# Adjacency converts issued further ahead and shared with a second engine, `u` stored through a TensorE transpose, and a shorter row epilogue

## The edit

- **Converts.** A unit is now counted across the two blocks of a pair in turn (even block, odd block, even block, ...), is loaded in that order, and is converted 14 units ahead of its use. Every fourth unit, always one of an even block, is converted by ScalarE as `sign(0.5 - x)` in int8; the join of such a unit masks the bit with one instruction that also does the OR. The first 14 units are converted before layer 0 begins.
- **`u`.** TensorE transposes `u` to rows, VectorE copies them out of PSUM, and ScalarE's queue stores rows of 128 floats (512 bytes), in two batches for each layer.
- **Epilogue.** Pairs of VectorE instructions become one `scalar_tensor_tensor` or two-scalar `tensor_scalar` for each 64-wide tile; the three steps on GpSimd and the two that make `H` move to VectorE (`H` in one instruction, with its factor 0.2 put into the copy of the transposed `h`). Layer 0 has 9 steps in place of 12, the others 8 in place of 9.
- **Order.** The epilogue starts and ends earlier within the following block; ScalarE copies the transposed `h` at the end of that block in place of the start of the next.

The core of the diff:

```diff
@@ -68,19 +68,21 @@
 QC = EARLY + 1
 URING = 2
 Q_AT, EXP_AT, PRODUCT_AT, HIGH_AT, REST_AT, MID_AT, LOW_AT = 5, 7, 1, 2, 4, 5, 7
-TAKE_AT = 1
...
-SPREAD_FROM, NEXT_H_AT = 3 * 2 + 0, 3 * 6 + 0
-PE_TURN_AT, PE_PROJ_AT = 6, 7
-ELU_AT = 6
-POOL_STEPS = (4, 8, 11)
-POOL_AT = (3, 4, 5)
+TAKE_AT = 0
+AHEAD = 14
+ACT_LATE = 2
...
+SPREAD_FROM, NEXT_H_AT = 3 * 1 + 2, 3 * 5 + 1
+PE_TURN_AT, PE_PROJ_AT = 5, 6
+ELU_AT = 5
+FACTOR_AT = 5
+U_BLOCKS = (1, 6, 6)
 PE_LAST = (0, 1, 5, 6)
-ACT_TURN_AT, ACT_PROJ_AT, ACT_FETCH_AT = 0, 1, 4
+ACT_TURN_AT, ACT_PROJ_AT, ACT_FETCH_AT = 7, 0, 4
...
+        def group_of(i):
+
+            return i // 16, i % 2, i % 16 // 2
+
+        def by_act(i):
+            return i % 4 == 2
...
+        def u_batch(layer, n):
+
+            first = U_BLOCKS[layer] * BT
+            return slice(0, first) if n == 0 else slice(first, T)
+
+        def u_batches(layer, b):
+            return 2 * layer + (1 if b < U_BLOCKS[layer] else 2)
...
-            def load(pair, u):
-                for g in range(NG):
-                    G = (2 * pair + u) * NG + g
-                    if not (isinstance(pair, int) and G < STAGES):
-                        sp.wait_ge(stage_read, G - STAGES + 1)
-                    sp.dma_start(stage(g % STAGES), adj[bass.ds(G, 1), :, :].rearrange("o p w -> (o p) w")
-                                 ).then_inc(adj_in[g % STAGES], 16)
-
-            blocks(load)
+            for i in range(NB * NG):
+                pair, u, g = group_of(i)
+                if i >= STAGES:
+                    wait_converted(sp, i - STAGES)
+                sp.dma_start(stage(i % STAGES), adj[(2 * pair + u) * NG + g]).then_inc(adj_in[i % STAGES], 16)
...
+            def turn_u(layer, n):
+
+                t = u_batch(layer, n)
+                pe.transpose(bank(n if layer else 1, 3)[0:t.stop - t.start, 0:P], vu[:, t, 1], ident[:, :]).then_inc(u_turned, 1)
...
                     pe.wait_ge(prep_copied, 2)
                 else:
                     project(-1, (b - 1) // 2, (b - 1) % 2)
+                if b == 2:
+                    pe.wait_ge(vu_ready, 1)
...
+                            if g == 4 and layer < 2:
+                                pe.wait_ge(vu_ready, epi(layer, 2, 1) + 1)
+                                pe.wait_ge(row_step, rows_done(layer, 6, 1))
+                                turn_u(layer + 1, 0)
...
                         if first and not u:
+                            if g == 1:
+                                pe.wait_ge(vu_ready, epi(layer, 0, 0))
+                                if not layer:
+                                    pe.wait_ge(u_copied, 1)
+                                turn_u(layer, 1)
...
-                        if layer == 0 and g in POOL_AT and not (first and not u):
-                            row_step_of_pool(POOL_STEPS[POOL_AT.index(g)], *before(pair, u))
-                    if layer == 0 and not (first and not u):
-                        keep(*before(pair, u))
-
-                def row_step_of_pool(s, pair, u):
-
-                    n = 2 * pair + u
-                    if s == 4:
-                        pool.wait_ge(mean_ready, 1)
-                        pool.wait_ge(row_step, n * ROW_STEPS[0] + s)
-                        pool.sem_inc(pool_passed, 1)
-                        last = pool.tensor_tensor(S[:, :, 0, :], mean[:, :].rearrange("p (o c) -> p o c", o=1).broadcast_to([P, BT, E1]),
-                                                  wide(small[:, 0, 0:BT], E1), ALU.mult)
-                    elif s == 8:
-                        pool.wait_ge(x_biased, 1)
-                        pool.wait_ge(row_step, n * ROW_STEPS[0] + s)
-                        pool.sem_inc(pool_passed, 1)
-                        last = pool.tensor_tensor(tiles(X, pair, u), tiles(X, pair, u), num[:, :, 0:C], ALU.add)
-                    else:
-                        row_rstd(pair, u)
-                        last = pool.tensor_tensor(num[:, :, 0:C], tiles(X, pair, u), wide(mv[:, :, 0], C), ALU.subtract)
-                    last.then_inc(row_step, 1)
+                        if layer == 0 and g == FACTOR_AT and not (first and not u):
+                            row_rstd(*before(pair, u))
 
                 def row_rstd(pair, u, half=None):
 
                     rstd(QUARTERS + nth(pair, u, half), small[:, 2, tt(half)], mv[:, tt(half), 1])
-
-                def keep(pair, u, half=None):
-
-                    t = tt(half)
-                    n = nth(pair, u, half)
-                    pool.wait_ge(h_ready, epi(0, pair, u, half) + 1)
-                    pool.sem_inc(pool_passed, 1)
-                    pool.tensor_scalar(num2[:, t, 0:C], hn[:, buf(u, half), t, :], 0.0, MIX, ALU.max, ALU.mult).then_inc(h_scaled, 1)
-                    pool.wait_ge(h_scaled, n + 1)
-                    pool.tensor_tensor(tiles(H, pair, u)[:, t, :], num2[:, t, 0:C], wide(offset[:, t], C), ALU.add).then_inc(h_kept, 1)
 
                 if layer == 1:
                     pool.wait_ge(x_added, shares(0, *LAST, 1))
...
+            def store_u(layer, n):
+
+                t = u_batch(layer, n)
+                act.wait_ge(u_copied, 2 * layer + n + 1)
+                act.dma_start(u_rows.rearrange("b t p -> (b t) p")[t], urows[0:t.stop - t.start, :]).then_inc(u_stored, 16)
 
             def fetch(n):
 
                 layer, b = divmod(n, NB)
-                if layer:
-                    act.wait_ge(u_stored[b % 2], urow_count(layer - 1, b // 2))
-                elif b:
-                    act.wait_ge(u_rest_stored, 16)
-                else:
-                    act.wait_ge(u_first_stored, 16)
+                act.wait_ge(u_stored, 16 * u_batches(layer, b))
                 act.dma_start(U[:, n % URING, :], u_rows[b:b + 1, :, :].rearrange("o t p -> o (t p)").broadcast_to([P, BW])
                               ).then_inc(u_in[n % URING], 16)
 
@@ -647,7 +652,7 @@
 
                 act.wait_ge(y_product, layer * NG + m + 1)
                 if layer == 1 and m == NG // 2:
-                    act.wait_ge(stage_read, NB * NG)
+                    wait_all_converted(act)
                 act.copy(parts(layer, m, 0), yf[:, m % 2, :, :, :]).then_inc(y_high, 1)
 
...
+                act.wait_ge(adj_in[i % STAGES], 16 * (i // STAGES + 1))
+                act.activation(edges(pair, g).bitcast(I8), stage(i % STAGES), ACT.Sign, bias=half_one[:, :], scale=-1.0
+                               ).then_inc(stage_read_act, 1)
+
+            act.wait_ge(cleared, 4)
             act.wait_ge(centred, 1)
             for n in range(QUARTERS):
...
                     fetch(0)
-                if 0 <= b - 2 < EARLY:
-                    exps(0, b - 2, b - 2, b - 1)
+                if b in (3, 5, 7):
+                    convert(2 * b - 4)
                 if 0 <= b - 3 < EARLY:
-                    high(0, b - 3)
+                    exps(0, b - 3, b - 3, b - 2)
                 if 0 <= b - 4 < EARLY:
-                    mid(0, b - 4)
-            act.wait_ge(vu_ready, NB)
-            act.dma_start(u_rows[1:NB].rearrange("b t p -> p (b t)"), vu[:, BT:T, 1], allow_slow_non_contiguous=True
-                          ).then_inc(u_rest_stored, 16)
-
+                    high(0, b - 4)
+                if 0 <= b - 5 < EARLY:
+                    mid(0, b - 5)
+            mid(0, EARLY - 1)
...
                             act.activation(ac[:, :, :], ac[:, :, :], ACT.Exp).then_inc(ac_ready, 1)
-                        if g == ACT_FETCH_AT and at + 1 < LAYERS * NB:
+                        i = b * NG + g - ACT_LATE + AHEAD
+                        if layer == 0 and AHEAD <= i < NB * NG and by_act(i):
+                            convert(i)
+                        if b == 0 and g == 4:
+                            store_u(layer, 1)
+                        if layer < 2 and b == NB - 1 and g == 6:
+                            store_u(layer + 1, 0)
+                        if b < NB - 1 and g == (6 if b == 0 else ACT_FETCH_AT):
...
                             mid(layer + 1, m)
                         if layer and g == ELU_AT and b:
                             elu(*before(pair, u))
-                        if g == ACT_TURN_AT and not first:
-                            turn_out(layer, pair - 1, u)
+                        if g == ACT_TURN_AT and 0 < b < NB - 1:
+                            turn_out(layer, *before(pair, u))
                         if g == ACT_PROJ_AT and not first:
...
             link(dve.memset(cc[:, 0:1], 0.0))
             link(dve.memset(mean[:, C:E1], float(N)))
 
-            def convert(pair, u, g):
-
-                G = unit(0, pair, u, g)
-                dve.wait_ge(adj_in[g % STAGES], (2 * pair + u) * 32 + 16 * (g // STAGES + 1))
-                if u and g >= 2:
-                    dve.wait_ge(edges_ready, pair * NG + (g - 1))
-                to = oddbits[:, g % 2, :] if u else edges(pair, g)
```

(180 more changed lines are left out.)

52 lines of the change are left out of this document (20 added, 32 removed).

## What the kernel has to compute

```python
h = jnp.maximum(_layernorm(x), 0.0)
# layer 0
wh = h @ weight_w
e = leaky_relu((wh @ a_src)[:, None] + (wh @ a_dst)[None, :], 0.01)
x = x + softmax(where(adj > 0, e, -1e9), axis=1) @ wh + bias
h0 = jnp.maximum(_layernorm(x), 0.0)
# layers 1 and 2
h = h0; outs = [h0]
for i in range(2):
    Wh = h @ W[i]
    u, v, c = Wh @ L1 @ a, Wh @ L2 @ a, lb @ a        # L1, L2: the halves of lin_w[i]
    att = softmax(where(adj > 0, leaky_relu(u + v.T + c, 0.2), -9e15), axis=1)
    h = 0.2 * h0 + 0.8 * elu(att @ Wh)
    outs.append(h)
x = x + concatenate(outs) @ mlp_w + mlp_b
```

## The kernel as it stood

| what | value |
|---|---|
| median of 3 runs | 761.45 us (760.15 to 762.6) |
| the profiled execution | 763.08 us; span in the trace 761.3 us |
| TensorE matmul busy | 630.6 us, 83% |
| VectorE busy | 622.0 us, 82% |
| ScalarE busy | 472.8 us, 62% |
| GpSimd busy | 143.7 us, 19% |
| DMA queue of the adjacency (q1) | 69.46 MB, 29.8% of 16 engines' span |
| chain that ended last | PE 48% of the span, DVE 8%, issue 3% |

### Profiler output for the unedited kernel

One profiled execution on the slowest core, in us unless ns is written; L12 is line 12 of the kernel. 1 busy time (PEld: TensorE's weight loads), 2 busy tenths in 40 slices (PEclk: granted clock), 3 DMA queues, 4 the chain that ended last, 5 costly groups with the idle time before them and its releaser, 6 DMA issues.

```text
span 761.3 us, 16422 instructions
## 1 busy us (share of the span) xinstructions
PE 630.6 (83%) x6561; PEld 598.7 (79%) x6561; DVE 622.0 (82%) x1263; ACT 472.8 (62%) x863; POOL 143.7 (19%) x120
## 2 busy tenths in 40 slices
PE   3836688787888876766999999997579999999985
PEld 2635678686877875655999999997479999999975
DVE  5689999899899997479877998887399778877782
ACT  2478567559676586176566677784287656766540
POOL 2223322514325144115000220120020000000000
PEclk9999799999999999967999999999789999999998
DMA  7998599899889910000000000000000000000000
GB/s 279 180 288 235 182 336 240 319 213 331 292 176 363 254 50 3 1 1 14 16 15 16 1 16 16 15 16 1 1 15 15 22 4 20 23 22 23 9 1 15
DMA packets 28204, 76.85 MB, mean 101 GB/s; under 512 B 15104, under 2 KB 16352, under 8 KB 19936
## 3 DMA queue, kind: packets, MB, share of 16 engines
q1 hardware_dynamic: 12096, 69.46, 29.8%
q10 hardware_dynamic: 16032, 6.34, 3.8%
HBM read 74.70 MB, written 1.10 MB: 100 GB/s over the span
## 4 chain that ended last, share of the span: by engine, by line
PE 48%; DVE 8%; issue 3%; ACT 1%; POOL 1%; ACTq 0%; DVEq 0%; POOLq 0%
PE ps L445 44%; PE ps L408 3%; PE ps L395 1%; DVE room L1049 1%; DVE room L1069 1%; DVE S L955 1%; ACT signs L694 1%; DVE yf L843 1%; DVE signs L895 1%; DVE yf L837 1%; DVE Y L852 0%; DVE S L960 0%; POOL Y L516 0%; POOL room L516 0%; DVE num L975 0%
## 5 line engine op out<-in xcount | busy, mean ns | idle before, releaser
L445 PE MATMUL ps<-Y,room 128*128 128x195 bf16 x4096 | 379.1, 254 | 67.4 <-DVE room L1049 44.0
L445 PEld LDWEIGHTS ps<-Y,room 128*128 128x128 fp8e4 x4096 | 361.4, 100 | 81.4 <-issue 63.9
L694 ACT ACTIVATE signs<-U,vc 128x512 int8<-128x512 f32 x640 | 403.5, 708 | 30.4 <-DVE room L1069 15.2
L1069 DVE SCALAR_TENSOR_TENSOR room<-mask,signs 128x512 uint32<-128x512 uint32 x192 | 139.0, 724 | 52.6 <-issue 52.1
L1049 DVE SCALAR_TENSOR_TENSOR room<-mask,room 128x512 uint32<-128x512 uint32 x192 | 138.5, 721 | 0.8
L445 PE MATMUL ps<-room 128*128 128x195 bf16 x1024 | 96.3, 254 | 9.5 <-DVE room L1049 6.0
L445 PEld LDWEIGHTS ps<-room 128*128 128x128 fp8e4 x1024 | 90.8, 100 | 12.2 <-issue 6.2
L445 PE MATMUL ps<-Yodd,room 128*128 128x195 bf16 x1024 | 91.3, 249 | 6.3 <-DVE room L1049 5.4
L445 PEld LDWEIGHTS ps<-Yodd,room 128*128 128x128 fp8e4 x1024 | 88.6, 98 | 7.6 <-issue 4.6
L604 ACT ACTIVATE hT<-ps 64x512 f32<-64x512 f32 (+1 forms) x27 | 14.7, 543 | 89.1 <-PE ps L395 89.0
L895 DVE TENSOR_SCALAR signs<-U,nvc 128x512 uint8<-128x512 f32 x128 | 66.6, 520 | 0.0
(11 more groups left out here) (113 smaller groups left out, 426.1 us busy)
## 6 DMA issues: line engine op xcount, KB each, us to landing
room<-adj_dram SPq DMA_DIRECT2D x64, 1024.0 KB, 9.1
U<-u_rows_dram ACTq DMA_DIRECT2D x24, 256.0 KB, 6.9
X<-x_dram SPq DMA_DIRECT2D x4, 256.0 KB, 4.0
out_dram<-X SPq DMA_DIRECT2D x7, 128.0 KB, 3.1
u_rows_dram<-vu ACTq DMA_DIRECT2D x17, 2.0 KB, 11.8
out_dram<-X SPq DMA_DIRECT2D x2, 64.0 KB, 1.6
rhs<-w_dram SPq DMA_DIRECT2D x1, 48.0 KB, 3.9
signs<-wT_dram SPq DMA_DIRECT2D x1, 48.0 KB, 3.5
```

Source lines behind the costliest of these rows:

```text
L445: last = pe.matmul(bank(u, i)[:, k * PARTS * E1:(k + 1) * PARTS * E1], weights(s, which, jj, i), yhat(layer, j, k), start=(j == 0 and k == ...
L694: last = act.activation(s8[:, jj * BW:(jj + 1) * BW], urow(layer, pair, u), ACT.Sign, bias=vc[:, j:j + 1])
L1069: dve.scalar_tensor_tensor(out=slot(s, 0), in0=edges(pair, g), scalar=bit, in1=signs[:, g % TSLOTS, :], op0=ALU.bitwise_and, op1=ALU.bitwi ...
```

## Forecast, written ahead of the run

The prediction took VectorE to bound layer 0, with the middle of layers 1 and 2 TensorE's. Blocks 24 plus ends 4 minus start 5 gave some 23 us gain, so 738 us, range 722 to 754.

## Timing with the edit

The edit saved 1.2% of the run time.

The changed kernel takes 752.36 us (median of 4 runs, 751.08 to 753.26), the kernel before 761.59 us beside it (4 runs): a ratio of 0.9879, 95% interval 0.9864 to 0.9895. It is 9.2 us faster. That lies in the forecast range of 722 to 754 us, but the forecast gain was 23 us.

What follows compares the result with a forecast made beforehand.

Steps and rivals of the forecast that it cites:

- VectorE bounds layer 0: Layer 0: VectorE sets the length, busy 29.2 us of a 31 us block, against TensorE 25.5 and ScalarE 21.1.
- The block at 28 us: Layer 0: a block falls from 31 to 28 us, with three engines near 26, a gain of 3 us in each of seven.
- About 20 us less on VectorE: Layer 0: 16 of 64 converts, 1.26 us each on VectorE, go to ScalarE, about 20 us less on VectorE.
- 24 + 4 - 5: Whole kernel: gain in layer 0's blocks plus gain at last block and layer seams minus later start, some 23 us.
- The 24: Layer 0's blocks: 3 us gained in each of seven, 21 to 24 us, entered in the sum as 24.
- The 4: Last block and the two seams between layers: a few short steps lost, some 4 us more gain.
- The 5: Start: first bits near 58 us in place of 53, 5 us lost, part covered by the vanishing 4-byte stores.
- the 8 us of waits: Layer 0 row work: VectorE's waits for GpSimd's steps vanish, 8 us in the two groups shown.
- another 4 us for smaller instructions: Layer 0 on VectorE: the smaller tile instructions give back an estimated 4 us of the savings.
- The rival that stayed small: ScalarE's in-order waits stall signs: blocks stay 31 us, start costs 8 us, time about 769 us; chance of slower 0.09.
- the vanished 4-byte stores: Start: the 4-byte stores that vanish cover part of the 5 us lost there; no separate size given.

## Review

### Why the prediction had the cause right and the size wrong

The main cause of the measured gain is that ScalarE took 16 of VectorE's 64 converts in layer 0. With all 64 back on VectorE and the rest of the change in place the kernel took 763.85 us, 1.0031 (1.0019 to 1.0044) of the kernel before; with the 16 on ScalarE it takes 752.36 us. That one part is worth 11.5 us, more than the net gain of 9.2 us; the rest of the change together was a small loss.

Two terms are used below. The first bits are the first negative bits that VectorE makes in layer 0. A block sum is its reduction of a finished block; blocks 0 to 6 end in seven of them, with six intervals between, the steady part of layer 0.

**VectorE bounds layer 0: held.** The forecast read this from VectorE being busy 29.2 us of a 31 us block. Taking ScalarE's share away again put 11.6 us of work back on VectorE in the six intervals and made them 12.75 us longer. From the start to the last sum of layer 0 VectorE's work fell by 11.5 us with the change and the time by 12.0 us.

**The block at 28 us: held.** The forecast said 31 would become 28, with VectorE at 27 and ScalarE and TensorE near 26. The interval between block sums is 27.8 us, of which VectorE is busy 26.3, TensorE 24.3 and ScalarE 24.0.

**"About 20 us less on VectorE": the converts held, where they pay did not.** VectorE's converts in the whole of layer 0 went from 81.7 to 60.1 us. But only 10 of the 16 lie in the six intervals that VectorE paces, and there they shortened the time by 12.75 us against the kernel with all converts on VectorE. Three lie ahead of the first bits: VectorE worked 3.9 us less there than with all converts, and the first bits came 1.7 us later all the same, because it waited 4.8 us for data in place of 0.6: loads stood behind ScalarE's converts for the stage to come free. The other three lie in block 0, where VectorE waited 4.45 us for ScalarE, which converts unit 14 only after its signs. With that convert ahead of the signs block 0 was 4.1 us shorter (750.32 us in all), but the six intervals of that trace were 3.5 us longer, with VectorE waiting 7.9 us for GpSimd's reciprocal root in place of 2.3; a granted clock of TensorE of 0.97 in place of 1.00 may have its part in this.

**The step that failed was the sum, "24 + 4 - 5".** It adds the gain in the blocks, the gain at the ends of the layers and the loss at the start. All three terms were too favourable.

- The 24 was seven blocks at 3 us or a little more. Block 0 is no steady block: it gained 1.6 us, the six intervals 19.4, together 21.0.
- The 4, for the last block and the ends of layers, was not there at all: the last block of layer 0 took 0.4 us more, layers 1 and 2 together 0.8 us more. So the shorter row work gained nothing there. ScalarE has a new wait of 1.2 us for the copied rows of `u` in the last block of layers 0 and 1; whether it cost time, and what else did, is not shown.
- The 5, for the start, was 8.7: first bits at 61.67 us, not near 58. The forecast had the data of 14 units in at 54 us, and the last of them was converted at 54.6. It allowed some 4 us behind that for VectorE. VectorE needed 7.0 us from there to the first bits, all but 0.8 of it busy, and the kernel before had shown such a tail of 8.6 us. Over the whole start VectorE's work rose from 35.7 to 44.8 us, three converts and seven joins, and its idle time stayed at 17 us. With ten units ahead in place of 14 (on another chip) VectorE had 5.5 us less work ahead of the first bits and 4.5 us more in the six intervals: most of the work at the start is work that the blocks were spared, and it has to be charged there when its gain is counted in the blocks. The forecast did both, and charged too little.

21.0 - 1.2 - 8.7 is 11.1 us, but for rounding the fall of the traced span from 761.3 to 750.1 us; the medians are 9.2 us apart. That the time still lies in the forecast range, which reached to 754 us, does not bear the sum out.

**Row work moved to VectorE: the 8 us of waits went, but were not free.** The forecast let 8 us of waits for GpSimd vanish and gave back another 4 us for smaller instructions. But over layer 0 VectorE's part of the row work grew: next `h` went from 7.4 to 10.7 us and `H` brought 2.3 us; the two packed steps take 13.1 us where the wide instructions took 7.1 us on VectorE and GpSimd did the rest. That is some 11.6 us more. (Part of the 7.4 is likely stall: the same 128x256 instruction takes 0.42 us at 146.00 us, and 1.25 us at 298.68, where GpSimd is at work beside it.) Moving the three GpSimd steps alone, in wide form, made the kernel before 3.3 us faster (0.9954, 0.9941 to 0.9967). The change without ScalarE's share was 1.9 us slower than the kernel before, so the remaining parts (packing, `H`, 14 units ahead, order, rows for `u`) lose some 5 us, if the parts add up; which of them loses most was not taken apart.

**The rival that stayed small.** The forecast feared that ScalarE's waits in order would stall the signs and make the kernel slower. With 16 converts that cost one wait of 4.45 us. The late loads at the start come on top. With 32 converts on ScalarE the limit moved to it: it was busy 168.4 of 171.2 us, the interval was 28.5 us, and VectorE stood idle for 22.8 us. The kernel stayed faster than the one before even so (757.25 us beside 769.12, on another chip). Shares between a quarter and a half were not run.

**Rows for `u`: a small gain in the forecast, a precondition in fact.** The forecast let the vanished 4-byte stores cover part of the loss at the start. Putting back the 4-byte stores alone cost 41 us against the change (793.32 us): block 1's signs waited 19.3 us, and ScalarE stood 12.9 and 13.9 us at the ends of layers 0 and 1, because the changed order puts its wait for the store ahead of the work that ends the layer.

### What to carry to other kernels

When a saturated engine is relieved, count the instructions that lie in the stretch that it paces, and price those alone. Here 10 of 16 converts lay there; the three ahead of the first bits and the three in block 0 were answered by new waits and gained nothing. Work that is done further ahead must be entered twice, as a gain in the loop and as a cost in front of it, and the cost must go down to the first useful instruction and not only to the arrival of the data. Before moving more work, add it to the receiver's busy time in the same stretch: here ScalarE was full at twice the share. And look at what stands behind a wait in the receiver's order: each late store of `u` held ScalarE's later work for 12.9 to 19.3 us.

### What the hardware showed beyond what was expected

A VectorE instruction of 0.69 us stands in the trace with 4.98 us before and 4.99 us after, next to GpSimd's bias add. Kernel before, then changed:

```profile
78.75 4.61 POOL L536 TENSOR_TENSOR X<-X,bias_sb 128x2048 f32<-128x2048 f32 x1
78.93 4.98 DVE L1069 SCALAR_TENSOR_TENSOR room<-mask,signs 128x512 uint32<-128x512 uint32 x1
```

```profile
88.78 4.63 POOL L576 TENSOR_TENSOR X<-X,bias_sb 128x2048 f32<-128x2048 f32 x1
...
88.97 4.99 DVE L1107 SCALAR_TENSOR_TENSOR room<-mask,signs 128x512 uint32<-128x512 uint32 x1
```

It starts 0.2 us after GpSimd's instruction and ends 0.55 us after it, in both kernels, so about 4 us of "busy" VectorE is a stall. I had taken it for a wait for signs. With both of the waits in block 0 taken away the pair stands there again, GpSimd's add from 83.51 us for 4.63 us and VectorE's instruction from 83.70 us for 4.99. The Trainium skill (SBUF — State Buffer, section "SBUF: two separate sides") says that the port pair which GpSimd shares with VectorE is an exclusive lock held for a whole instruction, also by a VectorE instruction with two SBUF inputs against a GpSimd one that reads SBUF; by that rule, the trace agrees.

A convert of 128x2048 int32 takes ScalarE 1.99 us and VectorE 1.25 us. Four 65-wide VectorE instructions that each do two operations take 0.87 us (line 1012, start to end), where one 256-wide with a single operation takes 0.42 us (line 975 before): two wide ones cost about as much as the four, so the packing saved nothing that shows here. A store of 3,584 single 4-byte elements landed after 15.8 us; with rows of 512 bytes the fetch that waits for a store of 24 rows was issued 3.0 us after it (509.96 and 512.94 us in the trace), so that store took at most 3.0 us. The Trainium skill (DMA: Bandwidth & Descriptors, section "Specifications") gives 512 bytes as the least transfer for full rate; the trace agrees in direction, and no run here shows the rate of either store.
